# Normalised rows and attention turned by transposing DMAs instead of by TensorE, in a gated cross-attention block with a feed-forward

## The diff under test

- Batches 1 to 3: the softmaxed attention is no longer divided in place and turned by TensorE. ScalarE writes the high f16 piece (scaled by 16384), VectorE the low one, and four transposing DMAs of 256 KB a batch turn them. ScalarE and VectorE then copy the turned pieces into `mixT` (f32r), scaled back. `attn` and `attnT` lie in the place of weights 5 to 10.
- Rows of the feed-forward: `norm_hi` and `norm_lo` split the normalised rows into f16 before they are turned; four transposing DMAs a batch write `rows16`, whose layout has the key block behind the row tile. The matmul reads four runs of 128 where it read 512 in a row. The events between units that turned rows are gone.
- All transposing DMAs are issued by SyncE, in one list with the loads: x^T of batch 1 is behind the attention of batch 1, the weights from unit 2 on behind the rows of batch 0.
- The scores of batch b+1 are issued wholly ahead of the mix of b; the first unit of the feed-forward waits for the rows of batch 0 through DMA.
- The check of the weights (`flag`) moves from batch 1 to the tail; two of the tail's additions move between GpSimd and VectorE.

```diff
+        attn = W16[:, 5:8, :].rearrange("p u f -> p (u f)")[:, 0:2 * T * S].rearrange("p (a t n) -> p a t n", a=2, t=T)
+        attnT = W16[:, 8:11, :].rearrange("p u f -> p (u f)")[:, 0:2 * T * S].rearrange("p (a t k m) -> p a t k m", a=2, t=T, k=T)
+
+        pieces = nc.alloc_sbuf_tensor_at("pieces", [P, 2, T, S], f16, offset=qk_at)
         csp1 = sb("csp1", [P, 2, CT, S], f32r)
         wqs = sb("wqs", [P, 2, 2, CT, P], f32r)
         mixT = sb("mixT", [P, 2, T, S], f32r)
@@ -74,6 +77,7 @@
         prod_sum = sb("prod_sum", [P, 1])
...
         half = sb("half", [P, T])
+        rsmall = sb("rsmall", [P, T])
         small = sb("small", [P, 2 + 2 + 2 * NU])
...
+        def by_key(dst, piece, k):
+            return dst[:, piece, k:k + 2, :].rearrange("p k (t m) -> p k t m", t=T)
...
+        def units(b):
+            for i in range(1, NU if b == B - 1 else NU + 1):
+                yield i, b * NU + i, (b * NU + i) % 2
...
+            def turn_rows(b):
+                if b > 1:
+                    sp.wait_ge(slot_ready, (b - 1) * NU)
+                for h in range(2):
+                    t = slice(2 * h, 2 * h + 2)
+                    for piece, done in ((HI, rows_hi), (LO, rows_lo)):
+                        sp.wait_ge(done, 2 * b + h + 1)
+                        sp.dma_start(rows16[:, (b + 1) % 2, piece, t, :, :].rearrange("p t k l -> p (t k) l"),
+                                     pieces[:, piece, t, :].rearrange("p t n -> p (t n)"), transpose=True).then_inc(rows_in, DMA)
+
+            def turn_attention(b):
+                if b > 1:
+                    sp.wait_ge(turned_hi, 2 * b)
+                    sp.wait_ge(turned_lo, 2 * b)
+                for h in range(2):
+                    t = slice(2 * h, 2 * h + 2)
+                    for piece, done in ((HI, attn_hi), (LO, attn_lo)):
+                        sp.wait_ge(done, (b - 1) * T + 2 * h + 2)
+                        sp.dma_start(attnT[:, piece, t, :, :].rearrange("p t k m -> p (t k) m"),
+                                     attn[:, piece, t, :].rearrange("p t n -> p (t n)"), transpose=True).then_inc(attn_in, DMA)
...
+            turn_attention(1)
             load_xt(1)
             load_weights(0)
             load_weights(1)
             load_x(2)
             load_x(3)
             load_xt(2)
+            turn_attention(2)
             load_xt(3)
+            turn_attention(3)
+            turn_rows(0)
             for u in range(2, NU):
                 load_weights(u)
+                if u == 6:
+                    turn_rows(1)
 
             for b in range(B - 1):
                 sp.wait_ge(y_ready, (b + 1) * T)
                 sp.dma_start(out[b], scaled[:, :, :].rearrange("p t n -> p (t n)")).then_inc(y_out, DMA)
+                if b + 2 < B:
+                    turn_rows(b + 2)
...
-                    sp.wait_ge(y_ready, b * T + t + 1)
+                for t in range(T - 1):
+                    if t == 0:
+                        sp.wait_ge(y_ready, b * T + 1)
+                    else:
+                        sp.wait_ge(y_last, t)
                     sp.dma_start(out[b][:, t * S:(t + 1) * S], scaled[:, t, :]).then_inc(y_out, DMA)
-                sp.wait_ge(y_last, 1)
...
-            def turn_attention(b, h):
...
+            def turn_first(h):
+                pe.wait_ge(attn_ready, T)
+                pe.wait_ge(qk_lo, 4 + 2 * h)
...
-                            pe.wait_ge((turned_lo, turned_hi)[h], 2 * b + 1 + h)
+                            pe.wait_ge(turned_hi, 2 * b + 1 + h)
+                            if b == 0 and h == 0:
+                                pe.wait_ge(turned_lo, 1)
                         if h == 0:
                             pe.wait_ge(xt_lo, b * T + t + 1)
+                            if b > 0:
+                                pe.wait_ge(x1_added, (b - 1) * T + t + 1)
                         for n, (k, xp, ap) in enumerate(steps):
-                            if t == 0 and h == 1 and n == 4:
-                                pe.wait_ge(turned_lo, 2 * b + 2)
+                            if t == 0 and n == 4:
+                                pe.wait_ge(turned_lo, 2 * b + 1 + h)
                             last = MM(slot[:, t, :], xs[:, xp, k, t * P:(t + 1) * P], mixT[:, ap, k, :],
                                       start=(h == 0 and n == 0), stop=(h == 1 and n == len(steps) - 1))
...
-                            last = MM(sc[:, 2 * s + m, :], gate_up_weight(i % NU, m, k), rows16[:, buf, ap, k, :],
+                            last = MM(sc[:, 2 * s + m, :], gate_up_weight(i % NU, m, k), rows16[:, buf, ap, :, k, :],
...
+                    if (t, i) == (0, z):
+                        pe.wait_ge(odd_summed, 1)
+                        MM(sc[0:1, 0, 0:1], oddp[:, 0:1], ones[:, 0:1], start=True, stop=True).then_inc(odd_total, 1)
...
             for b in range(B):
-                turn_attention(b, 0)
+                if b == 0:
+                    turn_first(0)
                 if b < B - 1:
                     scores(b + 1)
                 else:
-                    pe.wait_ge(first_hi, 2)
-                    pe.wait_ge(first_lo, 2)
+                    pe.wait_ge(exp_done, B * T)
+                    pe.wait_ge(rows_in, TURN)
                     gate_up(0, 0, 0)
-                turn_attention(b, 1)
+                if b == 0:
+                    turn_first(1)
...
-                if b == 2:
-                    pe.wait_ge(exp_done, B * T)
-                    pe.wait_ge(normed, T)
-                    for k in range(T):
-                        last = turn(sc[:, k, :], xn, k)
-                        if k % 2:
-                            last.then_inc(turned2, 1)
...
-                for kind, what, e, s in events(b):
+                for i, e, s in units(b):
...
+                    if i == NU:
+                        pe.wait_ge(rows_in, (b + 2) * TURN)
+                    gate_up(b, i, s)
+                    for d in downs_after(b, i):
+                        down(b, d)
...
+                if b > 1:
+                    act.wait_ge(attn_lo, (b - 2) * T + t + 1)
...
+            def attention_hi(b, t):
+                act.wait_ge(inv_ready, b * T + t + 1)
+                if b > 1:
+                    act.wait_ge(attn_in, (b - 1) * TURN)
+                A(attn[:, HI, t, :], work[:, t, :], ACT.Copy, scale=rinv[:, t:t + 1]).then_inc(attn_hi, 1)
...
+                if b == 0:
+                    act.wait_ge(turned, h + 1)
+                    A(mixT[:, HI, k:k + 2, :], slot[:, k:k + 2, :], ACT.Copy).then_inc(turned_hi, 1)
+                else:
+                    act.wait_ge(attn_in, b * TURN)
+                    act.wait_ge(mix_done, b * T)
+                    A(by_key(mixT, HI, k), attnT[:, HI, :, k:k + 2, :].rearrange("p t k m -> p k t m"),
+                      ACT.Copy, scale=1.0 / WEIGHTS).then_inc(turned_hi, 1)
...
+                if b > 0:
+                    act.wait_ge(rows_lo, 2 * b)
...
+            def norm_hi(b):
+                if b > 0:
+                    act.wait_ge(rows_in, b * TURN)
+                for h in range(2):
+                    act.wait_ge(normed, b * T + 2 * h + 2)
+                    A(pieces[:, HI, 2 * h:2 * h + 2, :], xn[:, 2 * h:2 * h + 2, :], ACT.Copy, scale=ROWS).then_inc(rows_hi, 1)
...
+                if b == 2:
+                    norm(0)
                 turned_hi_half(b, 1)
                 for t in range(T):
                     exp(b + 1, t)
                 if b == 2:
-                    norm(0)
+                    norm_hi(0)
                 if b > 0:
                     x_hi(b + 1, 0)
                 for t in range(T):
-                    divide(b + 1, t)
+                    attention_hi(b + 1, t)
...
             norm(1)
+            norm_hi(1)
...
+                    if i == NORM_AFTER and 0 < b < B - 1:
+                        norm(b + 1)
+                        norm_hi(b + 1)
...
+                    V.tensor_scalar(rsmall[:, t:t + n], rsum[:, t:t + n], 1.0 / WEIGHTS, None, ALU.mult).then_inc(sums_small, n)
+                    dve.wait_ge(sums_small, (b - 1) * T + t + n)
+                    V.reciprocal(rinv[:, t:t + n], rsmall[:, t:t + n]).then_inc(inv_ready, n)
+
+            def attention_lo(b, t):
+                dve.wait_ge(attn_hi, (b - 1) * T + t + 1)
+                V.scalar_tensor_tensor(out=attn[:, LO, t, :], in0=work[:, t, :], scalar=rinv[:, t:t + 1], in1=attn[:, HI, t, :],
+                                       op0=ALU.mult, op1=ALU.subtract).then_inc(attn_lo, 1)
...
+                if b > 0:
+                    dve.wait_ge(attn_in, b * TURN)
+                    dve.wait_ge(mix_done, b * T)
+                    V.tensor_scalar(by_key(mixT, LO, k), attnT[:, LO, :, k:k + 2, :].rearrange("p t k m -> p k t m"),
+                                    1.0 / WEIGHTS, None, ALU.mult).then_inc(turned_lo, 1)
+                    return
...
+            def norm_lo(b):
```

(131 more changed lines are left out.)

19 lines of the change are left out of this document (2 added, 17 removed).

## The program it belongs to

```python
def xattn(logits, features, Wq, bq, Wk, bk):           # D = 128
    query  = einsum('bnc,dc->bnd', features, Wq) + bq
    key    = einsum('bnc,dc->bnd', features, Wk) + bk
    attention = softmax(einsum('bnd,bmd->bnm', query, key), axis=-1)
    return einsum('bln,bmn->blm', logits, attention)

def ffn(x):                                            # 512 -> 1408 -> 512, ternary weights
    g = einsum('th,ih->ti', x, gate_w) * gate_s
    u = einsum('th,ih->ti', x, up_w) * up_s
    return einsum('ti,hi->th', silu(g) * u, down_w) * down_s

x = x + tanh(g_xattn[0]) * xattn(layernorm(x), ctx, Wq, bq, Wk, bk)
x = x + tanh(g_ffn[0]) * ffn(layernorm(x))
```

## The kernel as it stood

| | |
|---|---|
| median of 3 runs | 325.13 us (325.05 to 325.15) |
| the profiled execution | 325.47 us, span 323.4 us, granted clock 0.997 |
| TensorE busy | 313.6 us (97%) |
| chain of waits, TensorE's share | 91% |
| VectorE, ScalarE, GpSimd busy | 55%, 46%, 16% |
| feed-forward matmuls L328, L333 | 704 and 346, 379 ns each |
| mix matmuls L317 | 192, 392 ns each |
| exp L475, row norm L504, scaling of attention L480 | 691, 808 ns and 0.64 us for one tile of 128x512 |
| DMA engines, mean over the span | 24.16 MB, 75 GB/s |

### One profiled run, no edit

One profiled execution on the slowest core, in us unless ns is written; L12 is line 12 of the kernel. 1 busy time (PEld: TensorE's weight loads), 2 busy tenths in 40 slices (PEclk: granted clock), 3 DMA queues, 4 the chain that ended last, 5 costly groups with the idle time before them and its releaser, 6 DMA issues.

```text
span 323.4 us, 3839 instructions
## 1 busy us (share of the span) xinstructions
PE 313.6 (97%) x1498; PEld 175.8 (54%) x1498; DVE 178.7 (55%) x301; ACT 149.6 (46%) x227; POOL 53.2 (16%) x50
## 2 busy tenths in 40 slices
PE   7999999979999999999999999999999999999992
PEld 6788888867744454444445544444544444444441
DVE  2789999959775667327534423554433244231354
ACT  4797483995555465432245433223634323132440
POOL 1255717161000000006010000421000014000012
PEclk9999999999999999999999999999999999999998
DMA  7904930300555350000300000030000003000003
GB/s 276 417 23 171 411 136 0 130 0 2 195 197 195 108 185 2 0 0 2 130 0 2 0 0 1 2 130 0 2 0 0 2 1 130 2 0 0 0 4 134
DMA packets 5061, 24.16 MB, mean 75 GB/s; under 512 B 688, under 2 KB 944, under 8 KB 3632
## 3 DMA queue, kind: packets, MB, share of 16 engines
q1 hardware_dynamic: 4752, 23.35, 19.0%
q10 hardware_dynamic: 288, 0.52, 0.4%
HBM read 19.67 MB, written 4.19 MB: 74 GB/s over the span
## 4 chain that ended last, share of the span: by engine, by line
PE 91%; ACT 4%; DMA 1%; DVE 1%; issue 1%
PE sc L328 47%; PE slot L333 23%; PE slot L317 10%; PE slot L272 2%; PE slot L294 2%; PE sc L294 2%; DMA craw<-ctxT 1%; PE sc L288 1%; PE sc L290 1%; PE sc L289 1%; PE sc L272 1%; ACT work L475 1%; ACT xn L504 1%; ACT work L480 1%; ACT rows L559 1%
## 5 line engine op out<-in xcount | busy, mean ns | idle before, releaser
L328 PE MATMUL sc<-rows,W 128*128 128x512 f16 x704 | 158.8, 379 | 1.8 <-issue 1.8
L328 PEld LDWEIGHTS sc<-rows,W 128*128 128x128 f16 x704 | 68.7, 98 | 82.8 <-issue 2.2
L333 PE MATMUL slot<-W,hid 128*128 128x512 f16 x346 | 81.5, 379 | 0.0
L785 DVE SCALAR_TENSOR_TENSOR work<-sc,usc,craw 128x512 f32<-128x512 f32 x44 | 33.0, 751 | 87.5 <-ACT craw L568 87.5
L568 ACT ACTIVATE craw<-sc,usc 128x512 f32<-128x512 f32 x44 | 30.2, 686 | 96.0 <-PE sc L328 96.0
L333 PEld LDWEIGHTS slot<-W,hid 128*128 128x128 f16 x346 | 33.8, 98 | 41.1 <-DVE hid L790 0.5
L790 DVE TENSOR_TENSOR hid<-work,hid 128x512 f16<-128x512 f32 x44 | 33.5, 761 | 29.9 <-ACT hid L572 29.9
L572 ACT ACTIVATE hid<-work 128x512 f16<-128x512 f32 x44 | 27.7, 630 | 39.2 <-DVE work L785 38.5
L317 PE MATMUL slot<-mixT,xs 128*128 128x512 f32 x192 | 45.3, 392 | 0.0
L960 POOL TENSOR_TENSOR xraw<-X,xraw 128x512 f32<-128x512 f32 x14 | 17.4, 1268 | 153.9 <-DVE xraw L841 153.9
L317 PEld LDWEIGHTS slot<-mixT,xs 128*128 128x128 f32 x192 | 35.6, 188 | 7.1
(11 more groups left out here) (88 smaller groups left out, 210.5 us busy)
## 6 DMA issues: line engine op xcount, KB each, us to landing
wraw<-wu SPq DMA_DIRECT2D x11, 768.0 KB, 4.4
xraw<-xT SPq DMA_DIRECT2D x4, 1024.0 KB, 4.9
X<-x SPq DMA_DIRECT2D x4, 1024.0 KB, 10.2
out<-xraw SPq DMA_DIRECT2D x3, 1024.0 KB, 3.9
craw<-ctxT SPq DMA_DIRECT2D x3, 512.0 KB, 6.0
out<-xraw SPq DMA_DIRECT2D x3, 256.0 KB, 2.4
craw<-ctxT ACTq DMA_DIRECT2D x2, 256.0 KB, 4.3
work<-wqk SPq DMA_DIRECT2D x1, 256.0 KB, 4.0
```

The lines of the kernel that those rows point to most:

```text
L328: last = MM(sc[:, 2 * s + m, :], gate_up_weight(i % NU, m, k), rows16[:, buf, ap, k, :], start=(k == 0 and ap == HI), stop=(k == T - 1 and ...
L333: return MM(slot[:, t, :], hid16[:, hp, i % T, t * P:(t + 1) * P], down_weight(i), start=(i == 0 and hp == HI), stop=(i == stop and hp == LO))
L785: V.scalar_tensor_tensor(out=hid[:, n % 2, :], in0=sc[:, 2 * s + UP, :], scalar=usc[:, UP, u % NU:u % NU + 1], in1=silu_out[:, s, :], op0= ...
```

## Measured

The edit cost 5.7% of the run time.

The changed kernel takes 343.97 us (342.7 to 344.76) against 325.14 us (325.05 to 325.35): ratio 1.0574, 95% interval 1.0553 to 1.0595. It is slower by 18.8 us. Its four times scatter by 2.1 us, and the profiled one is the fastest of them (342.7 us), so spans in the traces differ by 17.5 us and not by 18.8.

A forecast was written before the change was run, and what follows sets the result against it. The prediction took TensorE to bound the kernel. It summed -5.2 (feed-forward turns), +5.8 (late last mix), +1 (DMA issue) and +0.5 (tail) to +2 us: 327 us, range 318 to 336.

The forecast's parts named there:

- the +5.8 us: End of the attention stage: the last mix starts near 82 us against 76.4, counted as +5.8 us in the sum.
- TensorE bounds this kernel: Whole kernel: TensorE's work is nearly the whole chain, with one gap of 1.57 us before the first gate/up group.
- the prediction had 50: Attention stage: weights and x (3.5 MB) queued behind batch 1's x^T push batch 2's x^T from about 45.4 to 50 us.
- only 1.4 us of delay on batch 2's mix: Attention stage: batch 2's pieces land near 57 us and its mix begins near 58 instead of 56.6.
- The mechanism was forecast: Before the first gate/up: norms, exps, row and attention pieces, then VectorE's low pieces make it start 6.5 us later than 71.9.
- to land near 78.5: Before the first gate/up: batch 0's rows, turned by DMA, land near 78.5 us.
- near 38.4: x^T of batch 1: last low piece ready near 33.5 us, then an x^T load of 4.9 us.
- batch 1's mix begins about where it does: Attention stage: despite x^T loads standing behind the transposing DMAs, batch 1's mix begins near 41 us.
- 2.4 us to land: Batch 2's attention pieces: transposing DMAs land in 2.4 us, as for a 256 KB store.
- 1 us for issuing one behind the other: Last mix of the attention stage: 1 us more if transposing DMAs are issued one behind the other.
- forecast -5.2 us: Feed-forward: one turn of eight (0.87 us) and two of half that leave TensorE in each of three batches, all gained.
- +0.5: Tail: 0.5 us added, as the flag is now read just before the last stores.

## Looking back

### Why the prediction was wrong

The change was forecast to cost 2 us (327 us, 318 to 336) and cost 18.8. "Slower" was right, and so was the place; the size was not. The term that failed is the +5.8 us by which the last mix of the attention stage was to start late: it started 21.0 us late (97.4 us for 76.4). (By the prediction's own times, 82 for 76.4, the term is 5.6; that changes nothing.)

**The main cause is that turning the attention left TensorE's list for a way through ScalarE, VectorE and SyncE, and VectorE's list had no room for it.** The low pieces are the remainders that VectorE writes when a value is split in two. In the stretch from batch 1's turned low pieces to batch 2's, VectorE was busy 14.2 of 14.6 us before. The low f16 pieces (3.3 us) and about 1 us of smaller changes brought it to 18.5 us of work, and the stretch took 22.2 us. TensorE's share fell to a mix and scores of 13.6 us, and it waited. VectorE's share of the chain of waits rose from 1% to 14% of the span, TensorE's fell from 91% to 68%. In the next stretch VectorE was not full (14.5 of 19.0 us before, 17.0 of 21.9 after).

The parts, each by a run that undid it (each to about 1 us, as the changed kernel's own times scatter by 2.1):

- Turning the attention of batches 1 to 3 by DMA: 11.4 us. With x^T of batch 1 loaded early and the first rows turned by TensorE the kernel still took 333.1 us, against 321.6 with attention and first rows wholly as before. This holds most of what the prediction did not see. It priced each engine's new work as a tail behind the last one's, and took "TensorE bounds this kernel" for the whole; it never looked at how full VectorE was in this stage.

  In the trace of the 333.1 us kernel the first gate/up begins 10.6 us later than before, as soon as VectorE has ended the low row pieces (82.4 us for 71.8). Of these, 7.6 us were lost between the turned low pieces of batches 1 and 2: VectorE had 4.3 us more work, and stood still 3.2 us more, mostly for ScalarE's scaling, which stood behind x^T of batch 2 (split at 49.7 us for 45.5; the prediction had 50, rightly, but put only 1.4 us of delay on batch 2's mix, which began 4.5 us late, at 60.8 for 56.3). The first gate/up then took 2.5 us more, at a granted clock of 0.50.

  That VectorE's list sets the pace is borne out by two runs. With 0.46 us less for each of four statistics a batch, which nothing on the attention's way needs, the changed kernel was 2.5 us faster. With the scaling ahead of x^T and statistics later in the lists, the 333.1 us kernel took 333.0.
- First rows through DMA: 5.7 us. The mechanism was forecast (norms, exps, row pieces, attention pieces, then VectorE's low pieces, then DMA) and is what the chain shows, one behind another with TensorE idle for 10.4 us. The rows were to land near 78.5 and landed at 92.5, mostly because all that stood before them was late: batch 2's mix was to begin near 58 us and began at 65.7, its main part at 69.5.
- The late x^T: 5.2 us. Its landing was read well, near 38.4 for 40.5. The failed step was "batch 1's mix begins about where it does". Its first four matmuls began at 43.75 and the rest at 48.3: GpSimd's row scale stood behind the split of x^T, VectorE stood 5.4 us for that scale, and the turned low pieces and the next row maxima stood behind it.
- The clock: about 2.9 us, and no term of the sum at all. TensorE's granted clock fell to about half after the waits: it was 0.50 from 48.3 to 52.0 and from 69.4 to 74.0 us. That is 1.2 of 2.4 GHz. With small products in the waits it stayed at 1.00 and the kernel took 341.1 us. The Trainium skill, page "TensorE: Matmul & The Clock Gate", Part 1, says that the array is at half rate unless activity releases it; this trace agrees, with 0.50 after the waits and 1.00 where they were filled.
- DMA transposition itself: small. Without the attention's transposing DMAs (the pieces copied unturned) the kernel took 340.9 us, 3.1 less, but in that trace 2.1 us came from batch 1's mix starting sooner, as its x^T was issued 1.5 us sooner, and only 0.4 from the way between the mixes of batches 1 and 2. The prediction allowed 2.4 us to land and 1 us for issuing one behind the other; the row pieces' last trip took 4.8 us, from 87.7 to 92.5. One transposing DMA of 256 KB held the issuing queue for about 1.35 us and landed after 3.2, against 2.4 to 2.9 for a store of that size. The Trainium skill, page "Advanced Engine Details and Errata", section X-Bar Transpose (TRN2), calls these DMAs as fast as regular ones; the landing times agree roughly, the time to issue is what differs here.
- Feed-forward: forecast -5.2 us with all of it counted, measured -3.7 in the changed kernel and -3.9 with only the rows of batches 1 to 3 through DMA (321.6 us, tail included). Two waits for the units' low pieces (1.2 us together) are new, since ScalarE does a batch's four norms and two row pieces in one go ahead of the next unit. The tail was forecast at +0.5 and measured at +0.2.

The clock and the DMA trip overlap with the first three parts and are not to be added to them. The first three make 343.97 - 321.64 = 22.3 us; the 11.4 is what the other two leave of it. How the 11.4 us split into VectorE's work, its wait for the scaling and the clock is read from the trace, not shown by runs that undid one at a time.

### What to carry to other kernels

Before taking work from the engine that is full, look at how full the others are in the same stretch: one at 97% there (VectorE, 14.2 of 14.6 us) is the next bound, and it gets the work that the DMA route needs (splits, copies, scales). Move what has a whole stage to land, as the feed-forward's rows did for 3.9 us, and leave where it is what the next step waits for. A load put behind a new wait in an in-order queue delays whatever stands behind its user on every engine (5.2 us here), and waits on TensorE were paid again in the clock (about 2.9 us).

### What the runs showed of the hardware

- A matmul whose moving operand comes in four runs of 128 f16 columns took the same time as one with 512 in a row: 379 ns. 704 of them took 158.8 us with all rows in a row, and the same with 528 of them in four runs.
- A transposing DMA of 256 KB cost its issuing queue about 1.35 us (four in 5.4 to 6.2 us), against 0.33 to 0.62 us for a load of 1 MB. They come in small packets: the changed kernel's 28 took the count from 5,061 to 34,630.
- VectorE's two copies of 1024 f16 columns into f32r took 1.28 us together at 68.7 us and 2.29 us at 46.6 us. There the first took 1.69 us: it started 0.1 us after a split of x^T on GpSimd and ended 0.55 us after that split did; the second took 0.68 us. That GpSimd held it is likely from these times and was not tested.
